# p and xt of levels 1 to 4 as 64x64 tiles of block-diagonal factors in a delta-rule attention kernel

**Profiler page.** One profiled execution on the slowest core, in us unless ns is written; L12 is line 12 of the kernel. 1 busy time (PEld: TensorE's weight loads), 2 busy tenths in 40 slices (PEclk: granted clock), 3 DMA queues, 4 the chain that ended last, 5 costly groups with the idle time before them and its releaser, 6 DMA issues. The chain is left out here.

```text
span 551.6 us, 26179 instructions; the slowest of 8 cores (540.9 to 551.6 us)
## 1 busy us (share of the span) xinstructions
PE 494.4 (90%) x11158; PEld 405.2 (73%) x11158; DVE 385.8 (70%) x1026; ACT 295.7 (54%) x751; POOL 233.7 (42%) x320
## 2 busy tenths in 40 slices
PE   6967999898989998999988989998998998889995
PEld 6755777677767866887877767877786877778883
DVE  1877669897868798778886988886789655133324
ACT  3733556974637569556564787564556442521010
POOL 3053354455464644555645445546365563110000
PEclk9978789999999999799999999999799988898887
DMA  7983011121212111212120211121100000000000
GB/s 213 301 260 102 6 48 41 31 71 32 72 29 87 48 39 31 71 32 71 32 88 25 61 31 60 33 61 32 60 14 22 24 2 4 2 1 1 0 1 19
DMA packets 23395, 29.79 MB, mean 54 GB/s; under 512 B 4656, under 2 KB 15856, under 8 KB 23280
## 3 DMA queue, kind: packets, MB, share of 16 engines
q1 hardware_dynamic: 23280, 28.11, 17.1%
HBM read 27.84 MB, written 0.26 MB: 51 GB/s over the span
## 5 line engine op out<-in xcount | busy, mean ns | idle before, releaser
L1391 POOL TENSOR_TENSOR ksuf<-ksuf,totals 128x256 f32<-128x256 f32 x96 | 68.5, 713 | 168.7 <-PE bank L442 93.4
L1108 DVE SCALAR_TENSOR_TENSOR conv<-bank,conv_all,conv 128x253 f32<-128x253 f32 (+2 forms) x288 | 124.7, 474 | 8.5 <-issue 0.4
L391 PE MATMUL bank<-hT,w_qkv 128*128 128x256 f32 x384 | 101.4, 411 | 0.0
L391 PEld LDWEIGHTS bank<-hT,w_qkv 128*128 128x128 f32 x384 | 73.7, 202 | 11.1
L1155 DVE TENSOR_TENSOR kq<-kq,totals 128x512 f32<-128x512 f32 x96 | 71.2, 742 | 15.2 <-PE bank L446 15.0
L826 ACT ACTIVATE conv<-bank,conv_all 128x256 f32<-128x256 f32 x96 | 40.0, 470 | 39.7 <-PE bank L391 39.2
L442 PE MATMUL bank<-kq,ksuf 128*32 128x32 f32 x2560 | 38.5, 200 | 8.4 <-ACT high L910 4.7
L871 ACT ACTIVATE X_low<-bank 128x64 f32<-128x64 f32 x64 | 14.3, 224 | 58.1 <-PE bank L515 56.3
L515 PE MATMUL bank<-X_low,IP_low 32*32 32x16 f32 x2048 | 30.6, 181 | 12.6 <-issue 7.6
L442 PEld LDWEIGHTS bank<-kq,ksuf 128*32 128x32 f32 x2560 | 29.4, 112 | 16.1 <-issue 13.2
L92 PE MATMUL bank<-ident 128*128 128x128 f32 x178 | 31.4, 325 | 8.1 <-DMA ident<-in_identity 3.8
(11 more groups left out here) (162 smaller groups left out, 1028.1 us busy)
## 6 DMA issues: line engine op xcount, KB each, us to landing
w_qkv<-in_w_qkv SPq DMA_DIRECT2D x48, 256.0 KB, 3.7
w_o<-in_wo SPq DMA_DIRECT2D x16, 256.0 KB, 2.7
w<-in_w SPq DMA_DIRECT2D x3, 1024.0 KB, 11.0
g_b<-in_g_b SPq DMA_DIRECT2D x16, 128.0 KB, 2.2
f_b<-in_f_b SPq DMA_DIRECT2D x13, 128.0 KB, 3.6
gate_T<-in_gate SPq DMA_DIRECT2D x1, 704.0 KB, 12.2
up_T<-in_up SPq DMA_DIRECT2D x1, 704.0 KB, 10.8
down_T<-in_down SPq DMA_DIRECT2D x1, 640.0 KB, 10.9
```

Of the source, the lines that this page charges most:

```text
L391: mm = pe.matmul(projected(i, s)[:, e * S:(e + 1) * S], w_qkv[:, s % 2, i, k, e * HD:(e + 1) * HD], hT[:, k, :], start=(k == 0), stop=(k = ...
L1108: op = dve.scalar_tensor_tensor(out=acc, in0=projected(i, s)[:, e * S:(e + 1) * S - back], scalar=conv_all[:, i, head, TAPS - 1 - back:TAP ...
L1391: pool.tensor_tensor(view, view, right.unsqueeze(2).to_broadcast([P, right.shape[1], m]), ALU.mult).then_inc(ks_up, 1)
```

**Timings so far.**

| what | value |
|---|---|
| time, median of 3 | 556.41 us (553.51 to 559.49) |
| profiled execution | 553.41 us |
| its span on the slowest core | 551.6 us |
| spans of the 8 cores | 540.9 to 551.6 us |
| granted TensorE clock, mean of that core | 0.942 |
| TensorE matmuls busy | 494.4 us (90%) |
| TensorE weight loads busy | 405.2 us (73%) |
| VectorE busy | 385.8 us (70%) |
| ScalarE busy | 295.7 us (54%) |
| GpSimd busy | 233.7 us (42%) |

**Reference program.**

```python
def _kda(q, k, v, g, beta):
    q = _l2norm(q) * scale
    k = _l2norm(k)
    def step(St, inp):
        qt, kt, vt, gt, bt = inp
        St = St * jnp.exp(gt)[..., None]
        err = jnp.einsum('bhk,bhkv->bhv', kt, St)
        St = St + bt[..., None, None] * kt[..., None] * (vt - err)[..., None, :]
        ot = jnp.einsum('bhk,bhkv->bhv', qt, St)
        return (St, ot)
    _, o = jax.lax.scan(step, S0, (qs, ks_, vs, gs, bs))
...
x = x + o @ wo      # then RMS norm, silu(h2 @ w1) * (h2 @ w3) @ w2, layer norm, a second FFN, layer norm
```

**Modification.**

`low` and `IP_low` hold 64 columns a chunk in place of 32: for 64 rows a block-diagonal 64x64 factor with two 32x32 blocks and zeros beside them. The products `inverse_p` and `inverse_xt` of the levels 1 to 4 run on two 64x64 tiles in place of four 32x32 tiles, 8 products in place of 16, with the same 16 moving columns. The copies into `low` and `IP_low` read each element of PSUM once for each block column and write it under a mask; `first_level` adds the two block columns first. So that P can be copied without a sign, beta is negative, which turns signs elsewhere. `pairs_level` is not touched. The cores of the diff:

```diff
-    masks_low = sb("masks_low", [P, LOW, CH * HB], I32)
-    eye_low = sb("eye_low", [P, LOW - 1, CH * HB])
+    masks_low = sb("masks_low", [P, LOW, CH * BLK], I32)
+    masks_p = sb("masks_p", [P, LOW - 1, CH * BLK], I32)
+    eye_half = sb("eye_half", [P, HALF])
-    low = sb("low", [P, LOW + 2, CH * BLK])
+    low = sb("low", [P, LOW + 2, CH * HALF])
-    IP_low = sb("IP_low", [P, LOW - 1, CH * BLK])
+    IP_low = sb("IP_low", [P, LOW - 1, CH * HALF])
...
@@ inverse_p, l < LOW
-                        for b, rows in enumerate(blocks):
-                            mm = pe.matmul(PB[rows, n * HB:(n + 1) * HB], low[rows, l, n * BLK:(n + 1) * BLK],
-                                           halves(X_low[rows, s % 2, 0, n * BLK:(n + 1) * BLK], 1 << l, 0),
+                        for r in (0, HALF):
+                            mm = pe.matmul(PB[r:r + HALF, n * HB:(n + 1) * HB], low[r:r + HALF, l, n * HALF:(n + 1) * HALF],
+                                           halves(X_low[r:r + HALF, s % 2, 0, n * BLK:(n + 1) * BLK], 1 << l, 0),
                                            start=True, stop=True)
@@ inverse_xt, l < LOW
-                        for b, rows in enumerate(blocks):
-                            mm = pe.matmul(XTB[rows, n * HB:(n + 1) * HB], IP_low[rows, l - 1, n * BLK:(n + 1) * BLK],
-                                           halves(X_low[rows, s % 2, 1, n * BLK:(n + 1) * BLK], 1 << l, 1),
+                        for r in (0, HALF):
+                            mm = pe.matmul(XTB[r:r + HALF, n * HB:(n + 1) * HB],
+                                           IP_low[r:r + HALF, l - 1, n * HALF:(n + 1) * HALF],
+                                           halves(X_low[r:r + HALF, s % 2, 1, n * BLK:(n + 1) * BLK], 1 << l, 1),
                                            start=True, stop=True)
@@ minus_last_p and one_minus_p, l >= LOW: the copies lose their factor of -1
@@ norms
-                dve.tensor_tensor(low[:, LOW + s % 2, :].rearrange("p (n i) -> p n i", n=CH), qk,
-                                  eye_blocks[:, :].unsqueeze(1).to_broadcast([P, CH, BLK]), ALU.mult).then_inc(bt_init, 1)
+                dve.tensor_tensor(low[:, LOW + s % 2, :].rearrange("p (n two i) -> p n two i", n=CH, two=2), qk,
+                                  eye_half[:, :].rearrange("p (two i) -> p two i", two=2).unsqueeze(1).to_broadcast(
+                                      [P, CH, 2, BLK]), ALU.mult).then_inc(bt_init, 1)
@@ copy_low
-                out = out.rearrange("p k (r two m) -> p k r two m", two=2, m=m)[:, :, :, 1, :]
-                src = ab_view(l).rearrange("p k n i -> p k (n i)").rearrange("p k (r m) -> p k r m", m=m)
-                mask = mask.rearrange("p (r m) -> p r m", m=m).unsqueeze(1).to_broadcast(list(src.shape))
+                out = out.rearrange("p k (n b r two m) -> p k n b r two m", n=CH, b=2, two=2, m=m)[:, :, :, :, :, 1, :]
+                src = ab_view(l).rearrange("p k n (r m) -> p k n r m", m=m).unsqueeze(3).to_broadcast(list(out.shape))
+                mask = mask.rearrange("p (n b r m) -> p n b r m", n=CH, b=2, m=m).unsqueeze(1).to_broadcast(list(out.shape))
                 dve.copy_predicated(out, mask, src).then_inc(b_ready, 1)
@@ one_minus_p, l < LOW
-                    dve.scalar_tensor_tensor(out=halves(IP_low[:, l - 1, :], m, 0),
-                                             in0=PB[:, 0:CH * HB].rearrange("p (r m) -> p r m", m=m), scalar=-1.0,
-                                             in1=eye_low[:, l - 1, :].rearrange("p (r m) -> p r m", m=m), op0=ALU.mult,
-                                             op1=ALU.add).then_inc(p_ready, 1)
+                    out = halves(IP_low[:, l - 1, :], m, 0).rearrange("p (n two r) m -> p n two r m", n=CH, two=2)
+                    src = PB[:, 0:CH * HB].rearrange("p (n r m) -> p n r m", n=CH, m=m).unsqueeze(2)
+                    mask = masks_p[:, l - 1, :].rearrange("p (n two r m) -> p n two r m", n=CH, two=2, m=m)
+                    dve.copy_predicated(out, mask, src.to_broadcast(list(out.shape))).then_inc(p_ready, 1)
@@ first_level
-                dve.scalar_tensor_tensor(out=by_chunk(first_y[:, 0, :]), in0=by_chunk(low[:, 0, :]), scalar=-1.0, in1=scale,
-                                         op0=ALU.mult, op1=ALU.mult)
+                first = low[:, 0, :].rearrange("p (n two i) -> p n two i", n=CH, two=2)
+                dve.tensor_tensor(by_chunk(first_y[:, 1, :]), first[:, :, 0, :], first[:, :, 1, :], ALU.add)
+                dve.drain()
+                dve.tensor_tensor(by_chunk(first_y[:, 0, :]), by_chunk(first_y[:, 1, :]), scale, ALU.mult)
...
```

More of the change, by code:

```diff
@@ L45 @@
 FFN_LOADS = 12
-CONSTANTS = 6
+CONSTANTS = 7
 def need(eng, sem, value):
@@ L310, in _ @@
                 load_qkv(i, 1)
-            sp.dma_start(eye_low[:, :, :], ins["eye_low"]).then_inc(const_in, 16)
+            sp.dma_start(masks_p[:, :, :], ins["p_masks"]).then_inc(const_in, 16)
+            sp.dma_start(eye_half[:, :], ins["eye_half"]).then_inc(const_in, 16)
             sp.dma_start(IP_low[:, :, :], ins["IP_low"]).then_inc(const_in, 16)
@@ L891, in minus_last_p @@
                     at = high_rows(n, HALF)
-                    op = act.activation(Pm_last[HALF:P, n * HALF:(n + 2) * HALF], PB[at:at + HALF, 0:2 * HALF], ACT.Copy,
-                                        scale=-1.0)
+                    op = act.activation(Pm_last[HALF:P, n * HALF:(n + 2) * HALF], PB[at:at + HALF, 0:2 * HALF], ACT.Copy)
                 op.then_inc(p_last, 1)
@@ L918, in spread_bt @@
                     op = act.activation(BT[rows, s % 4, :].rearrange("p (n i) -> p n i", n=CH)[:, :, rows],
-                                        low[rows, LOW + s % 2, :].rearrange("p (n i) -> p n i", n=CH), ACT.Copy)
+                                        low[rows, LOW + s % 2, :].rearrange("p (n two i) -> p n two i", n=CH, two=2)[:, :, b % 2, :],
+                                        ACT.Copy)
                 op.then_inc(bt_full, 1)
@@ L1123, in norms @@
                           for a in range(2))
-                qk = MB[1][:, QK:QK + CH * BLK].rearrange("p (n i) -> p n i", n=CH)
+                qk = MB[1][:, QK:QK + CH * BLK].rearrange("p (n i) -> p n i", n=CH).unsqueeze(2).to_broadcast([P, CH, 2, BLK])
                 dve.tensor_scalar(sk[:, :], kk, EPS, None, ALU.add)
                 dve.tensor_scalar(sq_eps[:, s % 4, :], qq, EPS, 4 * HD * EPS, ALU.add, ALU.mult)
-                dve.tensor_tensor(low[:, LOW + s % 2, :].rearrange("p (n i) -> p n i", n=CH), qk,
-                                  eye_blocks[:, :].unsqueeze(1).to_broadcast([P, CH, BLK]), ALU.mult).then_inc(bt_init, 1)
+                dve.tensor_tensor(low[:, LOW + s % 2, :].rearrange("p (n two i) -> p n two i", n=CH, two=2), qk,
+                                  eye_half[:, :].rearrange("p (two i) -> p two i", two=2).unsqueeze(1).to_broadcast(
+                                      [P, CH, 2, BLK]), ALU.mult).then_inc(bt_init, 1)
                 dve.drain()
@@ L1141, in scaled_v @@
                 need(dve, r1_ready, s - 1)
-                dve.tensor_tensor(r_tok[:, s % 2, :, :], MB[1][:, :].rearrange("p (n v) -> p n v", n=CH),
-                                  rho[:, :].unsqueeze(2).to_broadcast([P, CH, HD]), ALU.mult).then_inc(r_ready, 1)
+                dve.scalar_tensor_tensor(out=r_tok[:, s % 2, :, :], in0=MB[1][:, :].rearrange("p (n v) -> p n v", n=CH),
+                                         scalar=-1.0, in1=rho[:, :].unsqueeze(2).to_broadcast([P, CH, HD]), op0=ALU.mult,
+                                         op1=ALU.mult).then_inc(r_ready, 1)
             def level_kq(l, s):
@@ L1181, in one_minus_p @@
                     m = 1 << l
-                    dve.scalar_tensor_tensor(out=halves(IP_low[:, l - 1, :], m, 0),
-                                             in0=PB[:, 0:CH * HB].rearrange("p (r m) -> p r m", m=m), scalar=-1.0,
-                                             in1=eye_low[:, l - 1, :].rearrange("p (r m) -> p r m", m=m), op0=ALU.mult,
-                                             op1=ALU.add).then_inc(p_ready, 1)
+                    out = halves(IP_low[:, l - 1, :], m, 0).rearrange("p (n two r) m -> p n two r m", n=CH, two=2)
+                    src = PB[:, 0:CH * HB].rearrange("p (n r m) -> p n r m", n=CH, m=m).unsqueeze(2)
+                    mask = masks_p[:, l - 1, :].rearrange("p (n two r m) -> p n two r m", n=CH, two=2, m=m)
+                    dve.copy_predicated(out, mask, src.to_broadcast(list(out.shape))).then_inc(p_ready, 1)
                 else:
-                    dve.tensor_scalar(minus_P[:, :], PB[:, 0:CH * BLK], -1.0, None, ALU.mult).then_inc(p_ready, 1)
+                    dve.tensor_copy(minus_P[:, :], PB[:, 0:CH * BLK]).then_inc(p_ready, 1)
             def first_level(s):
@@ L1230, in residual @@
                 dve.tensor_tensor(r1[:, :, :], r_tok[:, s % 2, 1:CH:2, :],
```

(20 more changed lines are left out.)

**Estimate beforehand.** The prediction took TensorE, busy 90% of the span, as the bound: 556 us before, plus 24 for longer products, plus 4 for VectorE waits, less 7 filling idle time, gave 577 us, 8 times in 10 between 556 and 591.

**Effect.** New time over old: 1.1322, so slower.

| | us |
|---|---|
| before, median of 4 runs beside it | 556.72 |
| after, median of 4 runs | 629.27 (626.68 to 636.79) |
| ratio | 1.1322, 95% interval 1.1172 to 1.1471 |
| forecast | 577, range 556 to 591 |

The change costs 72.5 us.

The account below looks back on a forecast made before the run.

Parts of the forecast that it names:

- A 64x64 stage has a pitch of 0.57 us in place of 0.37, since the wider load sets the pace: TensorE's products of levels 1 to 4: eight loads in a row per tile remain, each wider; 0.17 to 0.20 us more per product.
- That is 22 to 26 us, nearly all on the path, less 7 us that fill idle time: TensorE, 128 products in 16 steps: 22 to 26 us added, of which some 7 us fill its 57 us of idle time.
- VectorE's 24 us of added work mostly hide, perhaps 4 us appear: VectorE's larger copies, factor writes and sum of halves: about 1.5 us a step, mostly behind TensorE; 4 us appear as waits.
- The clock was not in the sum at all, a term put at nothing: TensorE's clock: the prediction's sum held no term for a change in it.
- The strongest way to the other side is a better overlap of the two tiles, 0.27 us: Products of levels 1 to 4: loads in different rows overlap, 13 us back against 4, 547 us; faster by over 1%: 0.14.

**Why the prediction was right in its direction and wrong in its size.**

The main cause: VectorE's larger copies lengthened its chain ahead of the level-1 product from 3.64 to 5.32 us, and TensorE then waited about 1 us at that point in ten of the 14 steps that can be read. Behind the wait come the sparse 64x64 products, which multiply little (16 moving columns) for the time that they take, and TensorE's clock fell to half: for 177 us of the span in place of 47 (means of the eight cores). The stretch from the level-1 to the level-2 product took 6.48 us there, and 3.68 us with the wait filled by other products; filling it, with nothing else changed, took the kernel from 629 to 594 us.

- **"A 64x64 stage has a pitch of 0.57 us in place of 0.37, since the wider load sets the pace": right.** At full clock the stage took 0.57 to 0.58 us, and it kept 0.59 when its moving columns were doubled. The Trainium skill, TensorE: Matmul & The Clock Gate, section on LDWEIGHTS, says that a load's time goes with its columns and not its rows, as columns / 1.2 in ns; by that rule, as an estimate, 32 columns more are 27 ns. The traces agree with that difference: a load record took 138 ns for 64 columns and 108 for 32, and a record on one tile 71 ns against 46.
- **"That is 22 to 26 us, nearly all on the path, less 7 us that fill idle time": too large.** With the 64x64 products alone the kernel took 1.1% more, 6 us (interval 2 to 10). The pitch added its 26 us, but the 7 us of idle time filled were 18: TensorE's idle time fell from 44 to 26 us (means of the eight cores), and 15 of the 18 were gaps with nothing to wait for, 17 us before and 2 us with 8 products in place of 16. 26 less 18 is 8.
- **"VectorE's 24 us of added work mostly hide, perhaps 4 us appear": this is the step that failed.** The added work was larger too (busy 386 us before, 420 after), but the copies alone, with the old products, cost 28 us (ratio 1.051), seven times the term; by the estimate in the next point, the 57 us more at half clock that they brought are most of it. The forecast averaged the work over the step. It did not follow the one chain where the added work of the first level lies in a row: there VectorE had about 0.6 us to spare ahead of TensorE (its copy ended 0.61 us before the product started), and it lost 1.68. Nor did it see that the shift would make two untouched operations meet GpSimd's, which gave 0.77 of those 1.68 us.
- **The clock was not in the sum at all, a term put at nothing.** The two halves of the change cost 6 and 28 us alone, some 35 together, and 74 when combined (ratio 1.132). Time at half clock, as means of the eight cores: 47 us before, 52 with the products alone, 104 with the copies alone, 177 with both, 68 more than the two halves add. The stretch above gives a price: 6.48 us nearly all at half clock against 3.68 at full, so 43% of the time at half clock is lost. As an estimate by it, the 68 us cost 29 of the 39 us between 35 and 74, and the 130 us added in all cost 56 of the 74; the waits themselves are some 10 us more.
- **What makes the clock fall.** The 64x64 products with one delay of 1.9 us on VectorE, and none of the larger copies, took 624.2 us with 153 us at half clock, and the same products without the delay 567.3 us with 52. So the length of that chain, rather than the copies' load elsewhere, is enough to do it; the wait that the delay made was 1.8 us in place of 0.96, so the size is not the change's own. The products behind the wait count too: the clock fell behind all of 81 waits of about 1 us with 64x64 products of 16 moving columns, and behind 63 of 80 both with the old 32x32 products (584.2 us) and with 32 moving columns in the 64x64 ones (600.3 us, 98 us at half clock). The Trainium skill, TensorE: Matmul & The Clock Gate, section "What's actually happening", says that the clock is at half when TensorE has been idle and that activity releases it. The traces agree in that it fell behind a wait; but the wait was only 0.96 us, and the engine's records were busy for 7.17 of 8 us while it stayed at half.
- **"The strongest way to the other side is a better overlap of the two tiles, 0.27 us": did not happen.** The stages show 0.57 us in every kernel with 64x64 products at full clock.

What stays open: with the wait filled the kernel still took 594 us, 36 more than before. Of these, 6 are the products', the filler's own 1.1 us in each of 16 steps are some 17, and 12 us more at half clock some 5; the rest was not taken apart. The filling products end the wait and multiply as well, and which of the two keeps the clock up behind it was not separated. Why the idle time without a cause shrinks with fewer products was not tested; fewer instructions to bring in would fit (the instruction queue moved 89 packets before and 73 after), but with the larger copies alone, at 89 packets and the old number of products, it shrank as well, from 17 to 10 us.

**What to carry to other kernels.**

Before packing small products into larger tiles, count the loads in a row on one tile and their columns: eight of 32 columns took 0.37 us and eight of 64 took 0.57, though there were half as many in all. Price added copies on the shortest-slack chain, in order of time, and not by an engine's mean load; a chain with 0.6 us of slack that grows by 1.7 us also moves its operations against another engine's. Where TensorE is nearly saturated with sparse products, look at the granted clock behind each wait: behind a wait of 1 us the next 3.7 us of work took 6.5, and filling the wait with useless products won 35 us over the kernel.

**What the runs showed of the hardware that was not expected.**

- TensorE can be shown busy and still be at half clock. After a wait of 0.96 us it stayed there for some 7 us with its records busy without a gap; with 16 moving columns in the products around it the kernel spent 177 us at half clock, with 32 columns 98 us.
- A wait of about 1 us was enough for the clock to fall behind it: 81 times of 81 with 64x64 products of 16 moving columns, 63 of 80 with 32x32 products in their place.
- Twice the moving columns on a 64x64 tile cost nothing: the pitch of eight loads a tile was 0.57 to 0.58 us with 16 columns and 0.59 with 32.
- Halving 2,048 float32 products of 16 moving columns (4,096 matmul records) took 24 us off the kernel while the stages kept their pitch (ratio 0.957), and TensorE's gaps without a cause went from 12 to 23 us a core down to 3 to 4.
- A VectorE add of two SBUF operands took 292 ns alone and 670 (median, core 4) when GpSimd's multiplication had begun 0.3 us before it.
